# Reordering the second half of a recurrent layer: the next chunk's projections ahead of the output projection

### What does this kernel compute?

```python
def step(state, kv_t):
    wkv = state + eu * kv_t
    new_state = decay * state + kv_t
    return (new_state, wkv)

xn = layernorm(x)                      # x: (4, 4096, 1024)
k, v = xn @ Wk.T, xn @ Wv.T
r = sigmoid(xn @ Wr.T)
wkv = scan(step, 0, k * v)             # over the tokens, per channel
s = (r * wkv) @ Wo.T
Wm = sum(weights[i] * W[ids[i]] for i in range(8))
f = xn @ Wm.T + sum(weights[i] * b[ids[i]] for i in range(8))
g = f * sigmoid(f)
out = x + s * g
```

### What was edited?

The two branches of `back` become two sequences. The warm chunks keep their order. For the main chunks the transposes, k, v and r of chunk g + 1 are now emitted between the scans and the output projection of chunk g, and the FFN of a chunk follows the layernorm of the next. The throw-away output of the layernorm's square goes to the normalized-x buffer of its chunk (which the normalization then overwrites), no longer to `r_sb`.

```diff
-            p.add("S", (lambda tile, tb: lambda e: e.activation(
-                r_sb[:].bitcast(BF16)[:, 0:1024], tile, AF.Square,
-                accum_out=s_sumsq[:, tb:tb + 1]))(tile, tb),
-                  reads=(xr,), writes=("rsball", "lnsumsq"))
+            p.add("S", (lambda c, tile, tb: lambda e: e.activation(
+                xn_buf[c % 2][:, 0:1024], tile, AF.Square,
+                accum_out=s_sumsq[:, tb:tb + 1]))(c, tile, tb),
+                  reads=(xr,), writes=(f"xn{c % 2}t0", "lnsumsq"))
...
-    def back(g):
-        warm = g < NCH
+    def back_warm(g):
         transposes(g)
-        kv_mms(g, warm)
-        if warm:
-            stream_weight_dblk("wr", d_wr, g)
-            stream_weight_dblk("wo", d_wo, g)
-            emit_mix_jobs(8)
-            scans(g, with_wkv=False)
-        else:
-            r_mms(g)
-            quadrants_ffn(g)
-            scans(g, with_wkv=True)
-            quadrants_wo(g)
+        kv_mms(g, True)
+        stream_weight_dblk("wr", d_wr, g)
+        stream_weight_dblk("wo", d_wo, g)
+        emit_mix_jobs(8)
+        scans(g, with_wkv=False)
+
+    def head_main(g):
+        transposes(g)
+        kv_mms(g, False)
+        r_mms(g)
 
     load_x(0)
     load_x(1)
     front(0)
-    for g in range(NG):
+    for g in range(NCH):
         front(g + 1)
-        back(g)
+        back_warm(g)
+    head_main(NCH)
+    for g in range(NCH, NG):
+        front(g + 1)
+        quadrants_ffn(g)
+        scans(g, with_wkv=True)
+        if g + 1 < NG:
+            head_main(g + 1)
+        quadrants_wo(g)
```

### What did one profiled run look like?

How to read it: one execution, slowest core, us unless ns; L and a number is a source line. 1 busy time by engine, 2 the same in 40 slices (tenths; PEclk the granted TensorE clock), 3 DMA queues, 4 the chain that set the end, 5 groups by cost and what they waited for, 6 DMA issues and landing times.

```text
span 1063.9 us, 10930 instructions; the slowest of 8 cores (1046.2 to 1063.9 us)
## 1 busy us (share of the span) xinstructions
PE 541.5 (51%) x3490; PEld 344.1 (32%) x3490; DVE 409.7 (39%) x884; ACT 247.1 (23%) x515; POOL 0.2 (0%) x4
## 2 busy tenths in 40 slices
PE   0074654637273645663573483292292292384873
PEld 0052332515051433531441351170170170171541
DVE  3424344252524345235126126116216316315435
ACT  1323141313223132220420330330330330131120
POOL 0000000000000000000000000000000000000000
PEclk9995766657585857686696696596696697687896
DMA  6815527070715324001000100200200200200100
GB/s 193 283 48 191 150 88 219 19 237 3 235 53 185 119 120 158 1 1 42 38 1 33 47 1 1 79 1 0 79 2 0 79 2 0 80 1 1 41 1 39
DMA packets 21161, 76.27 MB, mean 72 GB/s; under 512 B 2666, under 2 KB 2666, under 8 KB 21106
## 3 DMA queue, kind: packets, MB, share of 16 engines
q1 hardware_dynamic: 21106, 75.58, 21.4%
HBM read 67.19 MB, written 8.39 MB: 71 GB/s over the span
## 4 chain that ended last, share of the span: by engine, by line
PE 44%; DVE 24%; DMA 17%; issue 7%; ACT 7%; DVEq 1%; SPq 0%; ACTq 0%
PE pf L428 12%; PE pf L436 11%; DMA wstage<-wsel 9%; DVE y_buf L466 8%; PE pf L539 7%; PE pf L512 5%; PE pf L495 5%; DVE s_sum L345 3%; DMA x_buf<-x 3%; DVE wkvf L480 3%; DVE outr L485 3%; DMA y<-x_buf 2%; PE pbt L392 2%; ACT xn_buf L379 2%; ACT xnt_buf L398 2%
## 5 line engine op out<-in xcount | busy, mean ns | idle before, releaser
L392 PE MATMUL pbt<-s_ident,xn_buf 128*128 128x128 bf16 x256 | 39.1, 280 | 266.5 <-ACT xnt_buf L398 231.4
L453 DVE TENSOR_TENSOR kv_buf<-k_sb,pf 128x256 f32<-128x256 f32 x128 | 53.9, 421 | 286.9 <-PE pf L428 182.6
L539 PE MATMUL pf<-w_wo,outr 128*128 128x512 bf16 x256 | 71.7, 449 | 156.3 <-DVE outr L485 156.3
L428 PE MATMUL pf<-xnt_buf,w_wk 128*128 128x256 bf16 x1024 | 149.3, 294 | 0.0
L436 PE MATMUL pf<-xnt_buf,w_wv 128*128 128x256 bf16 x1024 | 142.5, 285 | 0.0
L392 PEld LDWEIGHTS pbt<-s_ident,xn_buf 128*128 128x128 bf16 x256 | 19.7, 109 | 290.3 <-issue 282.0
L428 PEld LDWEIGHTS pf<-xnt_buf,w_wk 128*128 128x128 bf16 x1024 | 107.4, 106 | 18.7
L436 PEld LDWEIGHTS pf<-xnt_buf,w_wv 128*128 128x128 bf16 x1024 | 105.2, 103 | 17.5
L327 PE MATMUL pf<-wselbf,s_wik 128*128 128x512 bf16 x128 | 58.7, 558 | 74.6 <-DVE wselbf L322 69.6
L466 DVE TENSOR_TENSOR_SCAN y_buf<-s_dec,y_buf,kv_buf 128x256 f32<-128x256 f32 x120 | 90.2, 752 | 12.5
L348 ACT ACTIVATE r_sb<-x_buf 128x1024 bf16<-128x1024 f32 x32 | 33.8, 1056 | 263.7 <-DMA x_buf<-x 231.4
(11 more groups left out here) (44 smaller groups left out, 343.5 us busy)
## 6 DMA issues: line engine op xcount, KB each, us to landing
wstage<-wsel SPq DMA_DIRECT2D x64, 512.0 KB, 6.8
x_buf<-xw SPq DMA_DIRECT2D x8, 1024.0 KB, 9.0
x_buf<-x SPq DMA_DIRECT2D x8, 1024.0 KB, 4.9
y<-x_buf SPq DMA_DIRECT2D x8, 1024.0 KB, 4.0
wstage<-wk SPq DMA_DIRECT2D x8, 512.0 KB, 6.2
wstage<-wv SPq DMA_DIRECT2D x8, 512.0 KB, 6.1
wstage<-wr SPq DMA_DIRECT2D x8, 512.0 KB, 9.1
wstage<-wo SPq DMA_DIRECT2D x8, 512.0 KB, 8.8
```

What stands on the lines that cost most here:

```text
L392: p.add("T", (lambda par, dblk, tb, bank: lambda e: e.transpose(pb[bank][:, tb * P:(tb + 1) * P], xn_buf[par][:, tb * 1024 + dblk * P: tb ...
L428: p.add("T", (lambda par, eb, db, kbank: lambda e: e.matmul(pf[kbank][:, 0:TC], w_bf["wk"][:, db * 1024 + eb * P: db * 1024 + (eb + 1) * P ...
L453: p.add("V", (lambda eb, vbank, ksl: lambda e: e.tensor_tensor(out=kv_buf[:, eb * TC:(eb + 1) * TC], in0=k_sb[ksl][:], in1=pf[vbank][:, 0: ...
L539: p.add("T", (lambda par, tb, oc, eb, bank: lambda e: e.matmul(pf[bank][:], outr[:, eb * TC + tb * P: eb * TC + (tb + 1) * P], w_bf["wo"][ ...
```

### How fast was the old version?

| | before |
|---|---|
| median of 2 runs | 1073.08 us (1064.76 to 1081.4) |
| profiled execution, its time | 1065.45 us |
| profiled execution, span of the slowest core | 1063.9 us |
| PE busy | 541.5 us (51%) |
| DVE busy | 409.7 us (39%) |
| ACT busy | 247.1 us (23%) |
| chain of waits: PE, DVE, DMA | 44%, 24%, 17% |
| granted TensorE clock, mean of the span | 0.746 |

### Did it help?

Faster: a run takes 5.9% less time than it did.

The changed kernel takes 1004.87 us in the median, the kernel before 1067.64 us in runs on the same chips; the ratio is 0.9407, with a 95% interval of 0.9385 to 0.9428. The profiled execution took 1003.24 us.

A forecast was written before the change was run, and what follows sets the result against it. It took each chunk as one serial chain with TensorE waiting twice: 7 + 1.5 + 9 + 8.3 + 10.9 + 17.8 + 12.7 + 7 = 74.2 us a period. With both ends, 64 us less: 1008 us, range 985 to 1035.

The forecast's parts named there:

- start of the first output projection: First main-chunk projection, at 489.45 us before, comes some 16 us later because the next chunk's head is ahead of it.
- end of layernorm to start of scans: Between layernorm and scans, the last two FFN quadrants wait for their PSUM banks: about 11 us, 10.9 in the sum.
- the eleven k and v groups left behind the scans: After the scans, TensorE still has eleven of sixteen k and v groups to do: about 12.7 us, half cold.
- r (its matmuls): After the k and v groups, r takes about 7 us without its table load, against 8.2 us before.
- period, mean of six: From one output projection to the next: 74.2 us, 9 to 10 us less than before; six such periods.
- last period: The last projection needs no load, layernorm or head, so it comes about 34.5 us after the one before.
- TensorE fills part of both waits: Two FFN quadrants run under store and load; transposes and five of sixteen k and v groups run under the scans.
- The other two FFN quadrants get their banks back only behind the layernorm: In the FFN, PSUM eviction sits behind the layernorm, giving an estimated 11 us from layernorm's end to the scans' start.
- The PSUM banks (two for k, two for v) run out under the scans: Under the scans only five of sixteen groups fit; the products freeing the banks follow the scans in VectorE's queue.
- The projection starts warm; r loses its table load: Behind the scans, the projection takes 7 us instead of about 10, and r about 7 us instead of 8.2.
- The gains and losses at the two ends: First projection some 16 us later, last period about 34.5 us; last projection at 985 us instead of 1048.97.
- The way to no gain: Products and colder clock leave TensorE nothing under the scans: period about 84 us, end near 1068 us, no faster.

### Why was the prediction right?

The kernel became faster because TensorE does the next chunk's transposes and the first five of its sixteen k and v groups while VectorE runs the scans. Shown by holding the first transpose back until the scans were done, all else as changed: 1052.79 us instead of 1004.87 us, span 1050.9 instead of 1001.6 us. Of the 62.3 us of span that the change saved (1063.9 to 1001.6), 49.3 hang on that overlap. The profiled executions came from different sets of runs; by the ratios to the kernel before in each set (0.9812 and 0.9407), the overlap is worth 4.0 of the 5.9 percent, about 43 us. Either way it is most of the gain, and not all of it.

The prediction was 1008 us with a range of 985 to 1035; the median is 1004.87 us. Its level goes back to the first two runs of the kernel before, 1073.08 us in the median, where ten runs gave 1067.64 us; the saving is the fairer measure, 64 us forecast and 62.8 us measured. It rested on a sum along one chunk (a period, from one output projection to the next), and the trace bears out its terms:

| term, us | forecast | measured |
|---|---|---|
| start of the first output projection | 505.5 | 507.1 |
| projection and the VectorE work behind it | 8.5 | 8.7 |
| store and load of x | 9 | 9.0 |
| layernorm | 8.3 | 8.0 |
| end of layernorm to start of scans | 10.9 | 10.9 |
| scans | 17.8 | 17.5 |
| the eleven k and v groups left behind the scans | 12.7 | 12.7 |
| r (its matmuls) | 7 | 7.0 |
| period, mean of six | 74.2 | 73.9 |
| last period | 34.5 | 35.2 |
| start of the last projection | 985 | 985.8 |

Two places of the kernel before bear on the points below. In TensorE's timeline r pauses for ScalarE (shown for one chunk, the same in the next):

```profile
620.75 5.40 PE L495 MATMUL pf<-xnt_buf,w_wr 128*128 128x256 bf16 x48 [1.03 <-ACT r_sb L502]
```

In the chain of waits of the next chunk stand the load of a function table, for which r's first sigmoid waits, and the start of the scans:

```profile
703.36 1.28 ACT L502
...
720.85 0.75 DVE y_buf L466
```

Point by point:

- *TensorE fills part of both waits, the one for the store, the load and the layernorm and the one for the scans.* Half right. The overlap under the scans is what paid. The FFN runs in four quadrants on two PSUM banks, and moving the first two under the store and load paid nothing: before, r's end to the start of the scans took 10.4 us (710.42 to 720.85); now the third and fourth quadrant, ScalarE's load of another function table (1.28 us) and the gates (f times its sigmoid) take 10.9 us between layernorm and scans. The prediction's sum has this, since it charges the 10.9 us, but its words list the FFN's move as something that fills a wait. With the FFN put back directly behind r, and the overlap under the scans kept, the kernel took 979.92 us, 2.5% less than the changed one by the medians and 3.0% by the ratios to the kernel before.
- *The other two FFN quadrants get their banks back only behind the layernorm.* Right, and shown: with the FFN emitted ahead of the next layernorm, and TensorE's order untouched, the kernel took 928.13 us and a period 61.5 us instead of 73.9. The changed kernel gives away more there than it gained.
- *The PSUM banks (two for k, two for v) run out under the scans, because the products of k and v follow the scans in VectorE's queue.* As the trace shows it: the sixth group waits 12.03 us and starts 0.56 us after the first product starts (709.05 to 709.61). The Trainium skill, "PSUM — Partial Sum Buffer", section "Engine vs sequencer instructions", says that the queues of ScalarE and VectorE are strictly first in, first out; this trace agrees, with those 12.03 us. With the FFN emitted ahead of the layernorm, where the groups start later against the scans, the wait was shorter, 6.38 us, and ended as far behind the first product (672.38 to 672.95). That another order of the products, or more banks, would remove the wait was not tried.
- *The projection starts warm; r loses its table load.* Right: 7.07 us, at a granted clock of 1.00 (654.93 to 661.90), against 8.4 to 10.0 before, where one started at 0.50 (654.17 to 657.80); and no wait of 1.03 us for ScalarE within r. With the scans' overlap taken away the period was still about 2.4 us shorter than before, and these two terms (on the mean, 71.7 / 8 − 7.07 = 1.9 us, and 1.0 us), less half a microsecond for the FFN, add up to it. That is a sum over rows; no run took away one of the two alone.
- *The gains and losses at the two ends.* The first projection comes 17.6 us later (489.45 to 507.06), the last period is 25.9 us shorter (61.1 to 35.2 us), and six periods of 9.1 us less give 55 us: 55 + 25.9 − 17.6 = 63.3, where the span shows 62.3, since the last projection itself took 9.77 us in place of 8.86.
- *The way to no gain: nothing under the scans, a period of 84 us and 1068 us in all.* It did not occur, and it was sized too high: with that overlap taken away the period was 80.6 us and the time 1052.79 us. The 84 us left out the warm projection and the saved table load, which were still there without the overlap.

The sharing of `r_sb` between the layernorm's square and r had no part in the gain: with only the square's target changed, the kernel took 1071.73 us against 1072.36 us before, a ratio of 0.9978 (0.9943 to 1.0014).

### What carries over to other kernels?

Where the order of the calls is the order in each engine's queue, as here, look at every engine that has a share in the work that is moved. TensorE's FFN was moved under the load, its sigmoids and products were left behind the layernorm, and the move was worth nothing until they were moved too (1004.87 to 928.13 us by exchanging two lines). Add up the new period along the chain, term by term from the old rows, with what each engine's queue holds in front of it, and count the first and the last period by themselves, since a reordering shifts them by other amounts than the rest.

### What was unexpected in the hardware's numbers?

The wait behind the scans became shorter, from 19.53 to 12.03 us, and TensorE still comes out of it slow. The windows view of the kernel after (stretch, length, PE busy, granted clock, DMA) has the third FFN quadrant, the groups behind the stall of 12 us, what follows them, and the stall itself:

```profile
683.49:687.00 3.51, 3.51 (x9) 0.50 0.00 0
709.61:714.60 4.99, 4.99 (x24) 0.50 0.00 0
714.70:728.70 14.00, 14.00 (x129) 1.00 0.01 2
697.60:709.61 12.01, 0.00 (x0) 0.65 0.00 0
```

Both pauses of a period are followed by a stretch at the lower of the two levels, 1.2 GHz, in which TensorE is fully busy; before each of them it stood idle, and the granted clock of the stall itself is 0.65 on the mean. The groups of eight matmuls start 1.71 us apart at the lower level (711.27 to 712.98) and 0.87 us apart at 2.4 GHz (four of them from 693.05 to 696.54). The three groups that start between 709.61 and 714.68 take 5.07 us instead of 2.62, and the third FFN quadrant 3.57 us instead of 1.89 us: about 4.1 us of a period of 73.8 us. The Trainium skill, "TensorE: Matmul & The Clock Gate", section "Loop structure matters more than you think", shows a loop in which each matmul waits long for a DMA as the bad case, where the matmul then runs cold; the trace agrees, with 0.50 behind both pauses, of which one was a wait for VectorE and not for a DMA.

The kernel before lost about as much, in other places. The windows view of its groups behind the wait for load and layernorm:

```profile
685.83:690.90 5.07, 5.07 (x27) 0.51 0.00 0
691.00:702.00 11.00, 11.00 (x103) 1.00 0.01 1
```

There three groups took 5.06 us (685.83 to 690.89) instead of 2.62, and the projection behind the scans took 1.9 us more than 7.07 on the mean: about 4.3 us of a period of 83.1 us. So the reordering changed which matmuls are slow, and hardly how much they lose. The mean granted clock rose from 0.746 to 0.765.
